# An AdaLN feed-forward kernel: sample 1's pair products placed between the parts of sample 0's activation, the first weight block loaded in halves, 16 identity transposes at the head, and another evacuation order in step 3

**Trace summary.** The page is one execution under the profiler, slowest core; times in us unless marked ns, Lnnn a source line. Parts: engine busy times, 40 slices in busy tenths (PEclk is TensorE's granted clock), DMA queues, the critical chain, the costliest instruction groups (busy, mean ns, idle before and its releaser), DMA issues.

```text
span 821.2 us, 9900 instructions
## 1 busy us (share of the span) xinstructions
PE 740.1 (90%) x3112; PEld 470.2 (57%) x3112; DVE 528.1 (64%) x1911; ACT 349.4 (43%) x660; POOL 69.2 (8%) x40
## 2 busy tenths in 40 slices
PE   5977989997989999999999799999899997599927
PEld 2543444353434444444565588888778775367626
DVE  4568254415485756558476445134988988999985
ACT  1234332322443324243455544344454243499714
POOL 0002000201432202002203000000000000000000
PEclk9997999999999999999999999999999999799968
DMA  8978964312545655351303231231230327666406
GB/s 322 405 161 337 242 215 157 137 52 77 208 163 225 262 163 187 103 202 42 113 27 133 86 116 47 70 116 46 71 114 4 116 76 256 217 227 205 150 1 204
DMA packets 54134, 124.31 MB, mean 151 GB/s; under 512 B 7999, under 2 KB 33727, under 8 KB 48450
## 3 DMA queue, kind: packets, MB, share of 16 engines
q1 hardware_dynamic: 52786, 120.94, 42.4%
q10 hardware_dynamic: 1296, 2.74, 1.3%
HBM read 98.47 MB, written 25.19 MB: 151 GB/s over the span
## 4 chain that ended last, share of the span: by engine, by line
PE 64%; DVE 14%; ACT 11%; DMA 6%; issue 4%; SPq 0%; ACTq 0%; DVEq 0%
PE PS L834 21%; PE PS L894 14%; PE PS L1003 13%; PE PS L883 3%; DMA stage<-w_dram 3%; PE PS L1155 2%; DVE xp L1405 2%; PE PS L1115 2%; PE PS L925 2%; ACT blk L783 2%; DMA out_dram<-mr 2%; PE PS L1109 1%; PE PS L1037 1%; ACT qT L561 1%; ACT L690 1%
## 5 line engine op out<-in xcount | busy, mean ns | idle before, releaser
L834 PE MATMUL PS<-w_raw,x_raw 128*128 128x512 f32 x512 | 227.8, 598 | 10.9 <-DMA w_raw<-cond_w_dram 9.6
L834 PEld LDWEIGHTS PS<-w_raw,x_raw 128*128 128x128 f32 x512 | 96.0, 192 | 120.1 <-issue 119.6
L1003 PE MATMUL PS<-w_hi,xT_hi 128*128 128x512 f32 x256 | 102.5, 401 | 0.0
L1003 PE MATMUL PS<-w_hi,xT_lo 128*128 128x512 f32 x256 | 100.1, 391 | 0.0
L1003 PE MATMUL PS<-w_lo,xT_hi 128*128 128x512 f32 x256 | 99.8, 390 | 0.0
L561 ACT ACTIVATE qT<-PS,round_c 128x512 bf16<-128x512 f32 x64 | 40.4, 679 | 76.2 <-PE PS L883 76.2
L1255 DVE SCALAR_TENSOR_TENSOR gbuf<-PS,lnst,vecs 128x512 f32<-128x512 f32 x32 | 23.9, 750 | 75.7 <-PE PS L894 75.7
L480 POOL TENSOR_TENSOR xres<-xres,vecs 128x1024 f32<-128x1024 f32 x16 | 44.0, 2774 | 315.5 <-DMA xres<-x_tok_dram 315.5
L894 PE MATMUL PS<-w3q,qT 128*128 128x512 bf16 x256 | 61.3, 395 | 9.9 <-ACT qT L561 9.9
L1499 DVE TENSOR_REDUCE ksum<-kprod 128x16 f32<-128x64 f32 x392 | 66.4, 211 | 0.0
L894 PE MATMUL PS<-w1q,qT 128*128 128x512 bf16 x256 | 59.6, 387 | 2.2 <-ACT qT L561 2.2
(11 more groups left out here) (178 smaller groups left out, 1171.4 us busy)
## 6 DMA issues: line engine op xcount, KB each, us to landing
w_raw<-cond_w_dram SPq DMA_DIRECT2D x32, 1024.0 KB, 5.6
x_raw<-x_tr_dram SPq DMA_DIRECT2D x32, 256.0 KB, 6.3
stage<-w_dram SPq DMA_DIRECT2D x16, 512.0 KB, 13.4
xres<-x_tok_dram SPq DMA_DIRECT2D x8, 1024.0 KB, 9.2
x_scratch<-x1buf SPq DMA_DIRECT2D x16, 512.0 KB, 6.3
x1n<-x_scratch SPq DMA_DIRECT2D x16, 512.0 KB, 5.7
y_scratch<-y SPq DMA_DIRECT2D x16, 512.0 KB, 3.4
stage<-base_w_nat_dram SPq DMA_DIRECT2D x8, 512.0 KB, 9.7
```

What stands on the lines that cost most here:

```text
L834: mm = pe.matmul(PS[:, 2 * t + h, :], x_raw[pr][:, c, t * P:(t + 1) * P], w_raw[pr][:, c, h * H2:(h + 1) * H2], start=(pr == 0 and c == 0) ...
L1003: pe.matmul(PS[:, 2 * t + h, :], xx[:, c, t * P:(t + 1) * P], ws[c // 2][:, c % 2, h * H2:(h + 1) * H2], start=(c == 0 and xx is xT_hi and ...
```

**Old kernel.**

| | before |
|---|---|
| time, median of 3 runs | 821.1 us (820.75 to 825.47) |
| the profiled execution's own time, and its span | 823.01 us, 821.2 us |
| TensorE matmuls busy | 740.1 us (90%) |
| VectorE busy | 528.1 us (64%) |
| ScalarE busy | 349.4 us (43%) |
| 9.6 to 44 us | TensorE busy throughout, DMA share 1.01 to 1.14 |
| 44 to 60 us | TensorE busy 12.87 of 16.00, DMA share 0.62 |
| 60 to 80 us | TensorE busy 13.97 of 20.00, granted clock 0.74 |
| 80 to 100 us | TensorE busy 18.65 of 20.00, granted clock 1.00 |
| 100 to 120 us | TensorE busy 17.82 of 20.00, granted clock 0.91 |

**Reference program.**

```python
def _fake_quant_lastdim(x):
    s = jnp.max(jnp.abs(x), axis=-1, keepdims=True) / QMAX
    s = jnp.maximum(s, 1e-08)
    return jnp.clip(jnp.round(x / s), -QMAX, QMAX) * s

def _dyn_quant_linear(x, w, b):
    return jnp.einsum('bti,oi->bto', _fake_quant_lastdim(x), _fake_quant_lastdim(w)) + b

w = weight[adapter_ids]
h = jnp.einsum('bij,bkj->bik', x, w)          # L0 cond: one weight block per sample
h = _layernorm(h, gamma, beta)
h = _dyn_quant_linear(h, w1, b1)
h = jax.nn.gelu(h, approximate=False)
h = _dyn_quant_linear(h, w3, b3)
x = x + h
...
x = x + _L1_ffn_ref(_L1_cond_ref(x, ...), ...)
```

**Patch.** Five things move. The head of TensorE's list gets 16 transposes of the identity into banks 4 and 5. The first loads become x, then weight block (0, 0) in two halves with a semaphore each, then stages 0 and 1; before, stage 0 stood ahead of the weights. On TensorE, `l0(1, 1)` goes ahead of tile 0's transposes of sample 0, stage 12 and `l0(1, 2)` behind them and ahead of `product(0, 0, 1)`, and `l0(1, 3)` ahead of `product(0, 1, 1)`; stages 13 to 15 come last, and stage 12 uses the banks of the outputs. ScalarE's list follows, with tile 0's rounding no longer behind tile 1's square root, and VectorE quantises stages 12 and 13 between the layer norms of the two tiles, and 14 and 15 before it scales the first product. In step 3 ScalarE copies the transposes of `evac_T(1, 1, 3)` before `ln_root(2, 1)` rather than after it.

```diff
--- before.py
+++ after.py
@@ -79,11 +79,16 @@
 
         PS = ctx.enter_context(nc.psum_tensor("PS", [P, 8, H2], F32))
         T_BANK, O_BANK, LL_BANK, LG_BANK = 4, 6, 6, 7
-        BOTH = KC + 4
+        WARM = 16
+        IN_O = (1, 3, 5, 7, 9, 11, 12)
 
         def stage_bank(m):
 
-            return O_BANK if m < BOTH and m % 2 else T_BANK
+            return O_BANK if m in IN_O else T_BANK
+
+        def pair_loads(s, pr):
+
+            return 32 * s + (16 if pr == 0 else 32) + (16 if s >= HALF else 0)
 
 
         part_r = ctx.enter_context(ExitStack())
@@ -184,6 +189,7 @@
         c_mm, c_sb, c_st = sem("c_mm"), sem("c_sb"), sem("c_st")
 
         wld = [sem(f"wld{i}") for i in range(PAIRS)]
+        x00_ld, w00_ld = sem("x00_ld"), sem("w00_ld")
         whi_done, wlo_done, l0_pair, l0_evac = sem("whi_done"), sem("wlo_done"), sem("l0_pair"), sem("l0_evac")
         ln_step, ln_sqrt, q1_done, q2_done = sem("ln_step"), sem("ln_sqrt"), sem("q1_done"), sem("q2_done")
         t1_done, e1_done, m1_done, o1_done = sem("t1_done"), sem("e1_done"), sem("m1_done"), sem("o1_done")
@@ -288,10 +294,12 @@
                              x1buf[t][:, :]).then_inc(x1_st[t], 16)
 
 
-            load_x(0, 0)
+            sp.dma_start(x_raw[0][:, :, :], x_tr[0:1, :, 0:2, :].rearrange("a p c n -> (a p) c n")).then_inc(x00_ld, 16)
+            sp.wait_ge(ids_ld, 32)
+            a = sp.value_load(ids[0:1, 0, bass.ds(0, 1)], min_val=0, max_val=cond_w.shape[0] - 1)
+            for c, ld in ((0, w00_ld), (1, wld[0])):
+                sp.dma_start(w_raw[0][:, c, :], cond_w[bass.ds(a, 1), :, c, :].rearrange("a p n -> (a p) n")).then_inc(ld, 16)
             load_stage(0)
-            sp.wait_ge(ids_ld, 32)
-            load_w_only(0, 0)
             load_stage(1)
             for pr in range(1, PAIRS):
                 load_w(0, pr)
@@ -513,7 +521,7 @@
         def _(act):
             def split_hi(pr):
 
-                act.wait_ge(wld[pr], 32 * HALF + 16)
+                act.wait_ge(wld[pr], pair_loads(HALF - 1, pr) + 16)
                 nc.scalar.activation(w_hi[pr][:, :, :], w_raw[pr][:, :, :], ACT.Copy).then_inc(whi_done, 1)
 
             def evac_stage(m):
@@ -579,23 +587,23 @@
             evac_stage(KC)
             evac_stage(KC + 1)
             ln_root(0, 0)
-            ln_root(0, 1)
             evac_stage(KC + 2)
             evac_stage(KC + 3)
             quant1(0, 0)
             evac_T(0, 0, 1)
+            evac_stage(KC + 4)
+            ln_root(0, 1)
             quant1(0, 1)
+            evac_T(0, 1, 1)
             gelu(0, 0)
-            evac_T(0, 1, 1)
             quant2(0, 0)
-            evac_stage(KC + 4)
+            evac_l0(1, 0)
+            evac_l0(1, 1)
             evac_stage(KC + 5)
+            evac_stage(KC + 6)
+            evac_stage(KC + 7)
             gelu(0, 1)
             quant2(0, 1)
-            evac_l0(1, 0)
-            evac_l0(1, 1)
-            evac_stage(KC + 6)
-            evac_stage(KC + 7)
             act.dma_start(w24[:, :, :], head_w).then_inc(misc_ld, 16)
             act.dma_start(bcol[:, :], bias_col).then_inc(misc_ld, 16)
             act.dma_start(bnat[:, :], lora_b_nat).then_inc(misc_ld, 16)
@@ -631,8 +639,10 @@
                 quant1(s - 1, 0)
                 if s == 3:
                     composites_2()
+                    evac_T(s - 2, 1, 3)
                 ln_root(s - 1, 1)
-                evac_T(s - 2, 1, 3)
+                if s != 3:
+                    evac_T(s - 2, 1, 3)
                 quant1(s - 1, 1)
                 if s == HALF:
                     split_hi(3)
@@ -825,10 +835,16 @@
 
             def l0(s, pr):
 
-                pe.wait_ge(wld[pr], 32 * s + 32 + (16 if s >= HALF else 0))
+                if s == 0 and pr == 0:
+                    pe.wait_ge(x00_ld, 16)
+                    pe.wait_ge(w00_ld, 16)
+                else:
+                    pe.wait_ge(wld[pr], pair_loads(s, pr))
                 if pr == 0:
                     wait(pe, l0_evac, NTOK * s)
                 for c in range(2):
+                    if s == 0 and pr == 0 and c == 1:
+                        pe.wait_ge(wld[0], pair_loads(0, 0))
                     for t in range(NTOK):
                         for h in range(2):
                             mm = pe.matmul(PS[:, 2 * t + h, :], x_raw[pr][:, c, t * P:(t + 1) * P],
@@ -839,9 +855,9 @@
             def stage_T(m):
                 pe.wait_ge(st_q, m + 1)
                 for h in range(2):
-                    if m < BOTH:
-                        wait(pe, st_ev, 2 * (m - 2) + h + 1)
-                    elif m == BOTH:
+                    if m <= KC + 4:
+                        wait(pe, st_ev, 2 * (m - (1 if m == KC + 4 else 2)) + h + 1)
+                    elif m == KC + 5:
                         pe.wait_ge(e1_done, 2 + h + 1)
                     else:
                         pe.wait_ge(st_ev, 2 * (m - 1) + h + 1)
@@ -852,7 +868,7 @@
 
             def t_bank_free(s, t, which, h):
                 if which == 1 and s == 0 and t == 0:
-                    pe.wait_ge(st_ev, 2 * (BOTH - 2) + h + 1)
+                    pe.wait_ge(st_ev, 2 * (KC + 2) + h + 1)
                 elif which == 3 and s == 0 and t == 0:
                     pe.wait_ge(st_ev, 2 * (KC + 7) + h + 1)
                 elif which == 3 and s == NB - 2 and t == 0:
@@ -868,7 +884,7 @@
                 if t == 1:
                     pe.wait_ge(o1_done if which == 1 else o3_done, 4 * s + h + 1)
                 elif which == 1 and s == 0:
-                    pe.wait_ge(st_ev, 2 * (BOTH - 1) + h + 1)
+                    pe.wait_ge(st_ev, 2 * (KC + 4) + h + 1)
                 elif which == 1:
                     wait(pe, o3_done, 4 * (s - 1) + 2 + h + 1)
                 else:
@@ -895,6 +911,8 @@
                                        start=(c == 0), stop=(c == KC - 1))
                     mm.then_inc(done, 1)
 
+            for i in range(WARM):
+                pe.transpose(PS[:, T_BANK + i // 4 % 2, (i % 4) * P:(i % 4 + 1) * P], ident[:, :], ident[:, :])
             for pr in range(PAIRS):
                 l0(0, pr)
                 stage_T(2 * pr)
@@ -904,15 +922,15 @@
             l0(1, 0)
             stage_T(KC + 2)
             stage_T(KC + 3)
+            l0(1, 1)
             transposes(0, 0, 1)
+            stage_T(KC + 4)
+            l0(1, 2)
             product(0, 0, 1)
-            l0(1, 1)
             transposes(0, 1, 1)
+            l0(1, 3)
             product(0, 1, 1)
-            l0(1, 2)
-            stage_T(KC + 4)
             stage_T(KC + 5)
-            l0(1, 3)
             stage_T(KC + 6)
             stage_T(KC + 7)
 
@@ -1292,13 +1310,12 @@
             quantise_stage(KC + 2)
             dve.wait_ge(vec_ld, 16 * 2)
             layer_norm(0, 0)
+            quantise_stage(KC + 4)
             layer_norm(0, 1)
-            quantise_stage(KC + 4)
+            quantise_stage(KC + 6)
             dve.wait_ge(bias_ld, 16 * 2)
             dve.wait_ge(swld, 16)
-            scale_w1(0, 0)
-            range_w1(0, 0)
-            quantise_stage(KC + 6)
+            finish_w1(0, 0)
             finish_w1(0, 1)
             dve.wait_ge(misc_ld, 2 * 16)
             nc.vector.tensor_scalar(gate_c[:, 1:2], gate_c[:, 0:1], -1.0, None, ALU.mult).then_inc(gate_step, 1)
```

**Estimate beforehand.** TensorE's list was taken to bound the kernel where the change acts. 12.5 us for start and middle together and 4 us for step 3 came off 821.1, giving 804.6; forecast 805 us, range 798 to 813.

**Outcome.** The edit saved 1.6% of the run time.

The changed kernel takes 809.72 us (807.69 to 810.76, 6 runs) against 823.49 us for the kernel before in the same comparison (820.75 to 825.6, 6 runs). The ratio is 0.9835, with a 95% interval of 0.9808 to 0.9862, so about 13.6 us less, between 11.4 and 15.8. The profiled execution has a span of 809.0 us against 821.2.

The account below looks back on a forecast made before the run.

Parts of the forecast that it names:

- its sum: Whole kernel: 821.1 - 12.5 - 4 = 804.6 us, the start's gain counted inside the 12.5.
- The order in step 3: Step 3, product behind a copy: copy about 2.7 us earlier, shorter wait may keep the clock, 4 us less.
- The head: Kernel start: first pair starts at 7.0 us; with its faster run 4.5 us earlier, a gain ending at stage 11.
- "The identity transposes should have the clock up": Kernel start, first pair: clock already up, so 1.9 us less beside the 2.6 us of earlier start.
- "DMA is saturated from 9.6 to 44 us, so its range stays near 50.4": Stage 11 after the start: its range reduction stays near 50.4 us, so TensorE waits for it instead.
- The term for the middle: Stage 11 to step 2: l0(1, 1) fills 54.4 to 61.4, stage 12 quantised by 65.3; l0(2, 0) ends about 12.5 us earlier.
- The way to a slower kernel: Third pair's data land only about 85.4 us: step 2 starts some 3 us later; with step 3's gain lost, 824 us.

**Why the prediction was right, and where its steps missed.**

The forecast was 805 us with a range of 798 to 813, and 0.88 for faster by over 1%. The time is 809.7 us, 1.65% below that of the kernel before. Direction and range hold; of the 16.5 us of its sum, 13.6 came.

**The main cause** of the gain is the new order of sample 1's pairs among the parts of sample 0's activation, as forecast. Before, the next item in TensorE's list after the transposes of stages 10 and 11 (two row blocks of w3) was sample 0's first transposes. TensorE idled 7.12 us for them and then ran at a low clock. With a whole pair of 7.03 us in that place, and others before each product, the idle time between the transposes of stages 10 and 11 and step 2's first pair falls from 11.4 us (7.12, 0.78, 0.92, 0.43, 1.82 and 0.35) to 4.2 (3.11, 0.43, 0.35 and 0.35). The low clock cost 3.5 us there (transposes of 1.97 and 1.94 us for 1.04, a product of 5.28 for 3.62) and costs 1.8 now (1.35 for 1.04, 8.51 for 7.03). That is 8.9 us in sum, of 9.05 us by which the lead grows in that stretch. The kernel with this order alone, the head and step 3 as before, has a ratio of 0.9859 (0.9824 to 0.9894), which is 11.6 us. The rows of TensorE's timeline behind these sums, besides the 7.12 and 3.11 us, are these, before and after:

```profile
68.00 5.28 PE L894 MATMUL PS<-w1q,qT 128*128 128x512 bf16 x16 [0.78 <-ACT qT L561]
...
81.94 3.63 PE L894 MATMUL PS<-w1q,qT 128*128 128x512 bf16 x16 [0.92 <-ACT qT L561]
...
93.73 1.14 PE L849 MATMUL PS<-ident,stage 128*128 128x128 f32 x8 [0.43 <-ACT w3q L523]
...
104.44 1.15 PE L849 MATMUL PS<-ident,stage 128*128 128x128 f32 x8 [1.82 <-ACT w3q L523]
105.94 1.94 PE L883 MATMUL PS<-ident,gbuf 128*128 128x128 f32 x8 [0.35 <-ACT w3q L523]
```

```profile
94.14 1.14 PE L865 MATMUL PS<-ident,stage 128*128 128x128 f32 x8 [0.43 <-ACT w3q L531]
95.64 1.14 PE L865 MATMUL PS<-ident,stage 128*128 128x128 f32 x8 [0.35 <-ACT w3q L531]
97.14 1.15 PE L899 MATMUL PS<-ident,gbuf 128*128 128x128 f32 x8 [0.35 <-ACT w3q L531]
```

**The order in step 3** was forecast at 4 us. Alone it gave a ratio of 0.9954 (0.9924 to 0.9984), or 3.8 us. The copy no longer waits behind the square root, TensorE's wait fell from 4.25 to 0.98 us, and the product after it takes 3.63 instead of 5.31 us. What was not seen ahead is what limits it: in step 4 the last pair now waits 1.7 us for its load, because that load's buffer is freed by GpSimd's split of the base weights. That split started 13.4 us earlier than before (235.05 against 248.48), while TensorE had by then a lead of 15.1 us.

**The head, forecast to start the first pair at 7.0 us** and so 2.6 us earlier, did so (7.07). That this lead would end in a wait for stage 11 was right, and is shown: with the head alone the second pair started 4.35 us earlier, TensorE then idled 3.19 us ahead of the transposes of stages 10 and 11 and 10.59 instead of 7.12 us behind them, and the time did not fall (ratio 1.0025, 0.9998 to 1.0051).

**"The identity transposes should have the clock up"**, so that the first pair would take 1.9 us less, is the step that failed first. The first pair took 8.80 us, against 8.96 before and 7.03 for the next. The 16 transposes ran slowly themselves: a single one took 421 ns in the median, against 273 ns for the transposes of the stages at full clock. They ended at 4.87 us, TensorE idled 2.20 us before the weights came, and the granted clock was 0.50 from 8 to 10 us. (It reads 1.00 from 2 to 6 us, but so it does from 10 to 13 us in the kernel before, while the first pair ran slowly there too; in this first stretch the durations are what can be trusted.) With the head alone the pair took 7.10 us after an idle 1.89 us. In the two kernels with the same head and the scales' transfers moved it took 8.71 and 8.65 us, after 2.08 and 2.21 us. So the transposes can bring the clock up in time, and mostly did not. The Trainium skill (TensorE: Matmul & The Clock Gate, Part 1: The HAM clock gate) says that activity releases the throttle and that the number of slow matmuls at a kernel's start varies from run to run. The traces agree, with 7.10 against 8.65 to 8.80 us for the same instructions in four kernels, one trace each. The miss cost nothing in the changed kernel, since the lead was lost behind stage 11 in any case.

**"DMA is saturated from 9.6 to 44 us, so its range stays near 50.4"**, said of stage 11, named the wrong cause, and the number was 3.0 us off: stage 11 was there at 53.4 us. Bandwidth did not hold it: from 46 to 53 us the DMA engines moved 2 GB/s. The store of w1's scales holds it, 4 KB in 4-byte pieces, issued at 30.65 us, whose landing released the next instruction of the queue's list at 53.97 us:

```profile
30.65 0.39 SPq L279 DMA_DIRECT2D wscale_scratch<-wsc  x1
53.97 0.33 SPq L284 DMA_DIRECT2D vecs<-wscale_scratch  x1
```

With the store and its read back placed behind the next loads, the same block was there by 47.2 us and the kernel took 803.1 us. With only the read back moved, stage 11 was as late as ever (54.86 us), the wait before stage 12 was gone, and the kernel took 805.7 us. In all six traces with the store in its old place stage 11 was there between 48.8 and 54.9 us, and in both with the store moved it was there at 47.2 us or before.

**The term for the middle was too large.** Stage 11's delay set TensorE's list back: the pair that fills the old idle time was put at 54.4 us and began at 57.52. Stage 12, the wait behind it, was put at 65.3 us and came at 68.53: its data were there at 64.95 instead of the estimated 63, and quantising took 3.6 instead of 2.3 us. The forecast 3 us of idle time before it came (3.11), and so did the 1.5 us of low clock (8.51 against 7.03 us). Step 2's first pair, put at 94.5 us, began at 98.12. The sum also has a slip of its own: 94.5 against 107.67 us is 13.2 us earlier, and with 7.03 for 7.66 us of length the pair would have ended 13.8 us earlier, not 12.5. The trace shows a lead of 9.55 us at that start. Head and middle together were put at 12.5 us; their ratios alone, 1.0025 and 0.9859, make 9.6, with an uncertainty of 3 to 4. The 2.9 us between are as much as the whole sum is off, and the slip hid part of the miss: with 13.2 us the sum would have been 803.9. The range of 798 to 813 had room for it.

**The way to a slower kernel**, in which the data of sample 1's third pair land only at about 85 us, did not come: that pair began at 69.68 us with no idle time before it. Nor did all of the lead reach the end: 13.36 us in step 4 were 12.2 at the end of the span. Where the rest went was not followed.

What stays open is how a store issued after a load can hold that load's landing. Also, VectorE came to stage 11 at 50.4, 52.3 and 48.8 us in three traces with the old head and at 53.4, 52.9 and 54.9 us in three with the new one, all with the store in its old place. Whether the new head makes the store slower, or this is chance, three traces each do not settle.

**What to carry to other kernels.**

An item that fills a hole in an in-order list is worth the hole, if its inputs are there; look next at what ended the old hole, since that is the new limit. A lead at the start is worth nothing until the first wait that hangs on something the lead does not move, here a DMA, is gone: the same head gave nothing with that wait and some 2 to 4 us without it, with an uncertainty of about 2.7. Before putting a late load down to bandwidth, read the GB/s of the stretch in which it is awaited, and look for a small scattered transfer and a wait for it in the same queue's list.

**What the runs showed of the hardware.**

- A store of 4 KB in 4-byte pieces, behind a queue of large loads, took between 19.4 and 25.0 us from issue to landing in eight traces. The read back of the same scales, spread to 512 KB, took 3.7 to 6.6 us. The Trainium skill (DMA: Bandwidth & Descriptors, Specifications) puts line rate at transfers of 512 B or more and names a read-modify-write below that. With only the read back moved, the trace agrees in direction, with a DMA share of 0.99 at 37 GB/s from 46 to 53 us; in the changed kernel the same store was outstanding in that stretch with a DMA share of 0.01.
- That store delayed a load of 0.5 MB issued almost 5 us ahead of it: in two kernels with the new head and order VectorE came to the block at 53.4 and 54.9 us, against 47.2 us at the latest when the store came later.
- The granted clock of a kernel's first stretch can read 1.00 where matmuls are slow: single ones of the first pair took up to 1190 ns in the kernel before with a reading of 1.00, and 593 ns at its end.
- The same 16 matmuls at the head took 7.10, 8.65, 8.71 and 8.80 us in four traces after the same 16 transposes, and an idle 2.37 us in step 4 was followed by a product of 5.31 us in one kernel and of 3.63 us in another. Such steps of 1.7 us may be part of the spread of a kernel's times; no run here shows how much.
